# A fused stack of eight layers: order of the 16-head layers, PSUM banks for pieces, constant products in waits

## What was changed

In the 16-head layers the queries of the second batch go to bank 6 instead of bank 1, the first scores wait for half the queries only and come before `spread_values(1)`, and `place_values(1)` comes after the softmax of tile 0. The values of the last two tiles are made one tile at a time, the first ahead of the last turn, both in bank 3. ScalarE inverts the third pair's sums after the last tile's copies. In `l1f`, pieces use banks 2 and 3 in turn up to the first routed result. In the last four layers, TensorE multiplies the identity with constants, into a bank that nobody reads, after the variance products of the layernorm (5 products of 256 columns), after the scores of the one-head layer (6) and before the first turn of the last layer (6).

```diff
+TWO_SLOTS = sum(x[0] in ("proj", "gather", "flip", "nulls", "resflip", "cib")
+                for x in SCHEDULE[:SCHEDULE.index(("out", LOCAL_UNITS))])
...
+        Q_BANKS = (0, 6)
+        def value_bank(u):
+            return 3 if u == 3 else 7
...
         def slot(n):
-            return ps[:, 2 + n % 2, :] if n < ROUTED_FIRST else ps[:, 2, :]
+            return ps[:, 2 + n % 2, :] if n < TWO_SLOTS else ps[:, 2, :]
...
+            def idle_products(bank, n):
+                for _ in range(n):
+                    mm(ps[:, bank, 0:256], ident, const[:, 0:256])
...                                                    # TensorE: norm
                     mm(ps[:, 2 + b, :], mean_w, half(sq, b)).then_inc(s_var, 1)
+                if n >= LN_OF[4]:
+                    idle_products(5, 5)
...                                                    # TensorE: heads
                 def score(t):
                     b = t // 4
+                    if t == 4:
+                        pe.wait_ge(x["q"], 2)
...
-                def value(u):
+                def value(u, t0, t1):
                     b = u // 2
-                    pe.wait_ge(x["ptc"], GCH * (2 * u + 2))
-                    if u >= 1:
+                    pe.wait_ge(x["ptc"], GCH * (2 * u + t1))
+                    if u < 3 and u >= 1:
                         pe.wait_ge(x["o"], u)
-                    for k, q0 in ((0, 0), (1, 256)):
+                    if u == 3:
+                        pe.wait_ge(x["sub"], 16)
+                    q = slice(t0 * 128, t1 * 128)
+                    for k in range(2):
                         for c in range(GCH):
...
-                                last = mm(ps[g * 32:(g + 1) * 32, 7, q0:q0 + 256], w, pt_sb[u % 2][c][0:m, g, :],
-                                          start=(c == 0), stop=(c == GCH - 1))
+                                last = mm(ps[g * 32:(g + 1) * 32, value_bank(u), k * 256 + t0 * 128:k * 256 + t1 * 128], w,
+                                          pt_sb[u % 2][c][0:m, g, q], start=(c == 0), stop=(c == GCH - 1))
...
                 spread_values(0)
+                if i == 1:
+                    pe.wait_ge(f1["folda"], 2)
                 for b in range(B):
                     pe.wait_ge(s_y, 2 * n + b + 1)
-                    mm(ps[:, b, :], wt("WQ"), half(y, b)).then_inc(x["qp"], 1)
+                    mm(ps[:, Q_BANKS[b], :], wt("WQ"), half(y, b)).then_inc(x["qp"], 1)
                 pe.wait_ge(x["bd"], 1)
-                spread_values(1)
-                pe.wait_ge(x["q"], 2)
+                pe.wait_ge(x["q"], 1)
+                pe.wait_ge(s_y, 2 * n + 2)
...
                 score(0)
+                spread_values(1)
                 for t in range(8):
                     if t + 1 < 8:
                         score(t + 1)
+                    else:
+                        value(3, 0, 1)
                     turn(t)
                     if t >= 2 and t % 2 == 0:
-                        value(t // 2 - 1)
-                value(3)
+                        value(t // 2 - 1, 0, 2)
+                value(3, 1, 2)
...                                                    # TensorE: l1f
                 def slot_free(n):
-                    if n > ROUTED_FIRST:
+                    if n >= TWO_SLOTS:
                         pe.wait_ge(*read_out(n - 1))
-                    elif n == ROUTED_FIRST:
+                    if n in (ROUTED_FIRST, ROUTED_FIRST + 1):
                         pe.wait_ge(f1["gqc"], 1)
-                    elif n >= 2:
+                    elif 2 <= n <= TWO_SLOTS:
                         pe.wait_ge(*read_out(n - 2))
...                                                    # TensorE: result
+                    if r == 0:
+                        for n in (TWO_SLOTS - 1, TWO_SLOTS - 2):
+                            pe.wait_ge(*read_out(n))
...                                                    # TensorE: l2x, after the scores
                     last.then_inc(x2["sc"], 1)
+                idle_products(4, 6)
...                                                    # TensorE: l3f
+                idle_products(0, 6)
                 turn(0)
...                                                    # VectorE: heads
                 place_values(0)
-                place_values(1)
                 for t in range(8):
                     soft(t)
+                    if t == 0:
+                        place_values(1)
...                                                    # ScalarE: heads
-                    act.wait_ge(x["pv"], u + 1)
+                    act.wait_ge(x["pv"], u + 1 if u < 3 else 5)
...
                 for t in range(9):
                     if t >= 1:
                         turned(t - 1)
                     if t < 8:
                         soft(t)
-                    if t >= 3 and t % 2 == 1:
+                    if t >= 3 and t % 2 == 1 and t < 7:
                         inverse_sums((t - 3) // 2)
+                inverse_sums(2)
                 inverse_sums(3)
```

More of the change, by code:

```diff
@@ L1466, in outp @@
                     o = oT[:, u * 256:(u + 1) * 256]
-                    V.tensor_tensor(o, ps[:, 7, 0:256], o, ALU.mult).then_inc(x["o"], 1)
+                    V.tensor_tensor(o, ps[:, value_bank(u), 0:256], o, ALU.mult).then_inc(x["o"], 1)
                 place_values(0)
-                place_values(1)
                 for t in range(8):
                     soft(t)
+                    if t == 0:
+                        place_values(1)
                     if t >= 4 and t % 2 == 0:
@@ L2051, in heads @@
                     if i == 0:
-                        A(half(qT, b), ps[:, b, :], ACT.Identity, bias=bcol("bQ")).then_inc(x["q"], 1)
+                        A(half(qT, b), ps[:, Q_BANKS[b], :], ACT.Identity, bias=bcol("bQ")).then_inc(x["q"], 1)
                     else:
-                        A(half(qT, b), ps[:, b, :], ACT.Identity).then_inc(x["q"], 1)
+                        A(half(qT, b), ps[:, Q_BANKS[b], :], ACT.Identity).then_inc(x["q"], 1)
                 scale = DH ** -0.5 if i == 0 else D ** -0.5
@@ L2071, in inverse_sums @@
                 def inverse_sums(u):
-                    act.wait_ge(x["pv"], u + 1)
+                    act.wait_ge(x["pv"], u + 1 if u < 3 else 5)
                     o = oT[:, u * 256:(u + 1) * 256]
-                    link(A(o, ps[:, 7, 256:512], ACT.Ln))
+                    link(A(o, ps[:, value_bank(u), 256:512], ACT.Ln))
                     A(o, o, ACT.Exp, scale=-1.0).then_inc(x["inv"], 1)
```

## The program it belongs to

```python
def L0_xattn(q_input, kv_input, mask, ...):   # L1_xattn: the same without mask, other scale
    q, k, v = (16 heads of 8 numbers of q_input @ W_Q + b_Q, kv_input @ W_K + b_K, kv_input @ W_V + b_V)
    sim = einsum('bhqd,bhkd->bhqk', q, k) / sqrt(8);  sim = where(mask, -max, sim)
    return (softmax(sim) @ v) @ W_O + b_O       # 512 queries, 77 keys per batch, 2 batches

x = x + L0_xattn(layernorm(x), ctx, mask);  x = x + L0_ffn(layernorm(x))  # 8 experts + shared, top 2
x = x + L1_xattn(layernorm(x), ctx)
x = x + L1_ffn(layernorm(x))     # local 16-head attention, then routed attention on gathered tokens
x = x + L2_xattn(layernorm(x), ctx)   # one head, 77 keys, softmax
x = x + L2_ffn(layernorm(x))          # SiLU-gated shared expert and 8 experts by a hash of the token
x = x + L3_xattn(layernorm(x), ctx);  x = x + L3_ffn(layernorm(x))        # 8 experts, top 2
```

## The kernel as it stood

| what | us |
|---|---|
| median of three runs (lowest, highest) | 786.66 (784.44, 788.8) |
| the profiled execution's own time | 784.73 |
| its span in the trace | 782.8 |
| TensorE products busy | 674.7 (86% of the span) |
| TensorE weight loads busy | 491.5 (63%) |
| VectorE, ScalarE, GpSimd busy | 416.2, 389.1, 329.7 |
| share of TensorE on the chain that ended last | 67% |
| first 16-head layer, second one, roughly | 15 to 70, 173 to 221 |
| local and routed layer, from 222 on; last local projections and first routed pieces | about 420 to 470 |
| one-head layer and what follows | 619 to 783 |
| granted TensorE clock, whole execution | 0.942 |
| granted clock at 440 to 450, 630 to 640, 690 to 700, 700 to 710 | 0.66, 0.54, 0.67, 0.50 |

### Profiler output for the unedited kernel

One profiled execution on the slowest core, in us unless ns is written; L12 is line 12 of the kernel. 1 busy time (PEld: TensorE's weight loads), 2 busy tenths in 40 slices (PEclk: granted clock), 3 DMA queues, 4 the chain that ended last, 5 costly groups with the idle time before them and its releaser, 6 DMA issues.

```text
span 782.8 us, 13174 instructions
## 1 busy us (share of the span) xinstructions
PE 674.7 (86%) x4237; PEld 491.5 (63%) x4237; DVE 416.2 (53%) x1218; ACT 389.1 (50%) x1206; POOL 329.7 (42%) x519
## 2 busy tenths in 40 slices
PE   6898899987897789999998899899999869677882
PEld 3554344444465668778887779898889535266772
DVE  3662979867625567778887234535434352451112
ACT  3564444445643357675555355555556444523451
POOL 0000233310001388888887256767667100015761
PEclk9999999999999899999999899999999979967996
DMA  9910111100000000000000000000000000036883
GB/s 378 405 41 1 55 43 65 54 1 1 2 1 1 1 1 1 2 2 1 2 1 2 1 1 1 3 1 2 2 1 2 1 0 0 2 103 205 255 245 116
DMA packets 11171, 39.14 MB, mean 50 GB/s; under 512 B 2032, under 2 KB 4088, under 8 KB 10464
## 3 DMA queue, kind: packets, MB, share of 16 engines
q1 hardware_dynamic: 9632, 35.29, 12.6%
q0 software_dynamic: 1472, 3.02, 1.3%
HBM read 34.93 MB, written 3.38 MB: 49 GB/s over the span
## 4 chain that ended last, share of the span: by engine, by line
PE 67%; DVE 11%; ACT 7%; POOL 7%; issue 5%; DMA 2%; SPq 0%; DVEq 0%; POOLq 0%; ACTq 0%
PE ps L719 60%; PE ps L1031 3%; POOL arena L2375 2%; PE ps L822 2%; POOL arena L2390 2%; DMA arena<-token_rows,index 1%; ACT ln L2028 1%; DVE arena L1460 1%; ACT ln L2029 1%; DVE small L1459 1%; POOL ln L2390 1%; POOL arena L2379 1%; ACT arena L2059 1%; ACT arena L2145 1%; ACT arena L2068 1%
## 5 line engine op out<-in xcount | busy, mean ns | idle before, releaser
L719 PE MATMUL ps<-arena 128*128 128x128 f32 (+7 forms) x980 | 129.6, 337 | 26.0 <-DVE arena L1979 7.7
L719 PEld LDWEIGHTS ps<-arena 128*128 128x128 f32 (+5 forms) x980 | 101.1, 179 | 52.2 <-DVE arena L1460 13.6
L2390 POOL TENSOR_SCALAR arena<-arena,small 128x128 f32<-128x128 f32 (+1 forms) x160 | 92.7, 590 | 59.2 <-DVE small L1692 56.6
L719 PE MATMUL ps<-arena,w_1f 128*128 128x128 f32 (+3 forms) x416 | 91.5, 354 | 1.3 <-ACT arena L2190 1.0
L2351 POOL TENSOR_TENSOR arena<-arena 128x512 f32<-128x512 f32 x18 | 28.8, 1599 | 134.6 <-DVE arena L1541 134.6
L719 PEld LDWEIGHTS ps<-arena,w_1f 128*128 128x128 f32 (+1 forms) x416 | 64.3, 190 | 17.7 <-issue 13.3
L719 PE MATMUL ps<-y,shared_w 128*128 128x512 f32 x148 | 69.1, 610 | 1.9 <-DVE arena L1513 1.3
L719 PE MATMUL ps<-y,w_1f 128*128 128x256 f32 x256 | 67.8, 391 | 2.1 <-DVE ln L1658 2.1
L2424 POOL DMA_INDIRECT arena<-token_rows,index x23 | 22.4, 976 | 97.7 <-issue 96.5
L1658 DVE TENSOR_TENSOR ln<-ps,const 128x512 f32<-128x512 f32 x64 | 44.0, 688 | 31.5 <-PE ps L719 16.2
L2390 POOL TENSOR_SCALAR ln<-ln,small 128x128 f32<-128x128 f32 (+1 forms) x80 | 46.6, 594 | 22.6 <-DVE small L1692 21.0
(11 more groups left out here) (326 smaller groups left out, 1486.4 us busy)
## 6 DMA issues: line engine op xcount, KB each, us to landing
arena<-in_L SPq DMA_DIRECT2D x23, 514.0 KB, 5.0
w_1f<-in_L1f SPq DMA_DIRECT2D x1, 7168.0 KB, 30.7
arena<-expert_weights SPq DMA_DIRECT2D x8, 512.0 KB, 3.7
shared_w<-in_L SPq DMA_DIRECT2D x1, 2884.0 KB, 13.0
const<-in_const SPq DMA_DIRECT2D x1, 1437.0 KB
token_rows<-z SPq DMA_DIRECT2D x5, 256.0 KB, 2.6
null_sel<-in_null_sel SPq DMA_DIRECT2D x1, 1024.0 KB, 32.7
w_h<-in_hash SPq DMA_DIRECT2D x1, 1024.0 KB, 35.8
```

The source lines that it names most:

```text
L719: return nc.tensor.matmul(o, l, r, start=start, stop=stop, skip_group_check=True)
L2390: P.tensor_scalar(p[:, c0:c0 + m], p[:, c0:c0 + m], r, None, ALU.mult).then_inc(f1["nrm"], 1)
```

## Forecast, written ahead of the run

TensorE's in-order queue, waiting on short VectorE and ScalarE steps, was taken to set the end in each place. Terms: -1.8 + 0.4 - 1.7 - 2.1 = -5.2 us, from 786.66 to about 781.5 us, between 777 and 786.5.

## Timing with the edit

Change in run time: -1.5%.

The changed kernel takes 774.88 us (median of four runs, 771.23 to 779.14), the kernel before 787.73 us (784.44 to 789.03). The ratio is 0.9849 with a 95% interval of 0.9817 to 0.9881, that is 11.9 us faster (9.4 to 14.4, the ratio times 787.73). The forecast was 5.2 us, and the range began at 777 us.

What follows compares the result with a forecast made beforehand.

Steps and rivals of the forecast that it cites:

- Two banks: Routed pieces up to the first routed result: no wait for the previous eviction, three steps of 0.57 us saved, -1.7 us.
- Constant products: One-head layer and the norms of the last four layers: filled waits keep TensorE's clock up, net -2.1 us.
- 3.3 us back: One-head layer: filling the softmax wait returns about 1.7 us there and as much in the following norm, -3.3 us.
- 1.7 us of delay: One-head layer: five products behind the variance, about 2.1 us, push the queries' products by some 1.7 us.
- the other norms gain a little: Norms other than the one-head layer's and the following one: they wait longer and gain a little, -0.5 us.
- 16-head layers: Both 16-head layers: -1.8 us at their starts and +0.4 us at their ends.
- the start of each layer: Start of each 16-head layer: scores go first, the maximum starts about 1.0 us earlier; 0.9 us each, -1.8 us for two.
- net of +0.4 us for both: End of both 16-head layers: split values cost 0.5 us a layer, ScalarE's earlier copies save some 0.3 us; +0.4 us.

## Review

### Why the prediction was right in direction and wrong in size

The kernel got 11.9 us faster (ratio 0.9849, 0.9817 to 0.9881), and the forecast was 5.2 us. **The main causes are the second bank for pieces, which alone makes the kernel 7.6 us faster (ratio 0.9903, 0.9881 to 0.9925), and the constant products, which alone make it 6.5 us faster (0.9917, 0.9887 to 0.9947). Both together, with the 16-head layers as before, give 14.3 us (0.9819, 0.9796 to 0.9841).** Which of the two is worth more their intervals do not tell.

- **Two banks: the term that failed most.** The prediction took an eviction of 0.57 us from the chain, counted three such steps and booked 1.7 us. With two banks alone the stretch from the first one-hot copy to the end of the routed layer fell from 192.3 to 185.8 us, 6.5 us. The time of an eviction (the copy of a piece out of its bank) was the wrong row: in the longest wait TensorE stood not for the copy's 0.45 us but for its turn in ScalarE's order. The gathered keys were ready at about 439.6 us, their copy came at 441.78, behind two exponentials that waited for a maximum, and TensorE stood 2.00 us. Two more waits took 0.72 us (VectorE's own copy of 0.62 us) and 0.65 us (again a copy behind exponentials), and the products behind the first two ran at 1.2 GHz (2.77 us for twelve instructions that take 1.50). The prediction had no term for this clock. The idle of TensorE in front of each piece, with what ended it, would have told this before.
- **How much of it is the clock.** The stretch from the first one-hot copy to the second group of null keys took 42.18 us before and 35.38 with two banks alone. Of these 6.8 us TensorE's busy time gave 3.7 (36.65 to 32.94 us, with the granted clock at 1.00 instead of 0.92) and its idle time 3.1. The clock alone does not bring its share: with one bank and constant products in its waits, the clock stayed at 2.4 GHz through the same stretch, and the stretch's end came 2.1 us sooner. So some 4.7 us came only with the second bank; what two banks give at a low clock no run shows. As a whole the kernel with products in the waits was no faster (1.0018, 0.9995 to 1.0042): in its trace the next piece waited longer, and a later fall of the clock took 1.6 us. A quicker TensorE alone meets the same loop of bank and eviction.
- **Constant products: right mechanism, terms too small.** The forecast was 2.1 us. In the one-head layer it was close: 3.3 us back and 1.7 us of delay by the five products behind the layernorm's variance were forecast, and the measured delay is 1.25 us (the kernel without those five products gets it back and loses nothing), the return 3.4 us. The step that failed is "the other norms gain a little", 0.5 us: with constant products alone the last layer's router ran at 2.4 GHz (16 instructions of small products in 1.95 us instead of 3.17) and its part took 1.4 us less, the two layers ahead of it 1.2 us less, and the rest of the last layer 1.4 us less in the trace. One trace is against booking all of this to the products: with the 16-head layers alone and no constant product the router's part took the same 16.28 us, where three other traces without them have 17.64 or 17.65. For the six products ahead of the last layer's first turn the prediction had no term, and what they add is not settled: without them the kernel took 775.5 us, by its interval the same as with them.
- **16-head layers: booked as 1.4 us, no gain that shows on top of the other two parts.** The prediction booked 0.9 us for the start of each layer. The first maximum of the scores came 0.84 us sooner in the first layer and 0.5 us in the second, where the first scores wait for the eviction of the first queries, and these for the last copy of the weight folding, in whose bank they now lie. The end costs 0.4 us in each layer, twice the 0.2 that the prediction's net of +0.4 us for both came to, as half the columns take 1.00 us instead of 0.82. Without this part the kernel was not slower: ratio 0.9819 (0.9796 to 0.9841) against 0.9849 (0.9817 to 0.9881). Alone it took 782.4 us with runs from 778.6 to 788.32, a gain of 4.7 us (1.0 to 8.4) by the ratio. Why is open: its one trace, of its slowest execution, shows 0.6 us less in these layers and 4.7 us more in two layers that were not changed (44.24 instead of 39.59 us).
- **What the traces add up to and what the runs vary by.** Of the 13.5 us between the two spans, 1.35 us lie in the expert layer that was not touched (90.98 instead of 92.33 us), and 1.9 us in the first 16-head layer (50.79 instead of 52.70 us). Over all profiled executions that layer took 50.8 to 53.6 us with the 16-head part and 52.7 to 53.8 us without it, the expert layer 91.0 to 92.6 and 92.2 to 92.6 us: one pair of traces does not tell what of this is the change. The other way round, the changed kernel's trace shows only 4.8 us in the routed stretch, since the clock fell just ahead of it: four products of 512 columns took 5.24 us, where they take 3.60 before and with two banks alone.

The Trainium skill, "TensorE: Matmul & The Clock Gate", section "A second HAM failure mode: psum-queue depth-cycling", says of a bf16 kernel that short idle spells of TensorE between groups of products, as it cycles through PSUM banks, make its clock swing between the two levels. This case's trace agrees: behind waits of 2.00 and 0.72 us the same twelve instructions took 2.77 us, and 1.50 us with the waits filled. Filling them gave 2.1 us at the end of the stretch, and the second bank 6.8 us.

### What to carry to other kernels

Where one bank serves a row of pieces, judge a second bank by the idle time of the writing engine in front of each piece, by what the evicting engine has in its order ahead of the eviction, and by the clock of the products behind the waits, not by the duration of the eviction alone: here 3.1 us of idle time went and 3.7 us of busy time. Constant products paid where TensorE waited for the softmax and full-width products followed (2.2 us net in the one-head layer and behind it); where they stand ahead of products whose operand is ready sooner they delay them (1.25 us here). A fuller wait is not a shorter one: filling it kept the clock up, but only the second bank took the loop of piece and eviction off the path.

### What the runs showed of the hardware

The granted clock of an unchanged stretch differs between executions. The second 16-head layer took 48.9 to 49.1 us in most profiled executions, but 51.7 us in that of the kernel with one bank and constant products in its waits, where nothing had been changed up to there: the twelve instructions of a turn, which transposes a tile of exponentials, took 2.82 us instead of 1.53 in two turns, and the clock was 0.50 through ten microseconds.

```profile
182.00:192.00 10.00, 9.20 (x44) 0.50 0.00 0
```

(Windows view of TensorE in that execution: stretch, length, busy, granted clock, share of DMA, GB/s.) The execution of the changed kernel without the six last constant products took 51.8 us there. The Trainium skill, "TensorE: Matmul & The Clock Gate", Part 1, says that the number of products at the lower clock at a kernel's start differs between runs of one kernel; these traces show the like in the middle of one, with 2.7 us. The six constant products ahead of the last layer's first turn did not find a fast clock but brought it back: they took 4.81 us where six like them take 2.80, behind 9.5 us in which TensorE was busy for 3.3 and 3.7 us of products at a granted clock of 0.50, and the eight instructions behind the second turn then took 1.06 us, where they take 1.92 in the kernel before and 1.91 in the changed kernel without the six.
